# Experts of a mixture layer in blocks of 384 slots in place of 256, with the rounds of blocks written out

## The chip, the cores and the metric

The kernel runs on one core of a Trainium2 chip. TensorE multiplies matrices, VectorE and ScalarE work element by element, GpSimd and SyncE (SP) issue transfers. The time is the device time of one launch in microseconds, the median of several runs.

## What is computed

A graph of 3125 nodes with 256 features goes through two rounds of a graph layer and a mixture of experts, each with a layer norm ahead of it and a residual around it. The change touches the last of them, the second mixture of experts:

```python
def _L1_ffn_ref(x, Wr, br, ln_g, ln_b, W1, b1, W2, b2):
    logits = xt @ Wr + br                       # 3125 tokens, 8 experts
    probs = jax.nn.softmax(logits, axis=-1)
    top_p, top_idx = jax.lax.top_k(probs, TOP_K)        # TOP_K = 2
    weights = top_p / top_p.sum(axis=-1, keepdims=True)
    xn = (xt - mu) * jax.lax.rsqrt(var + LN_EPS)
    xe = xn[None, :, :] * ln_g[:, None, :] + ln_b[:, None, :]
    h = jax.nn.gelu(jnp.einsum('end,edh->enh', xe, W1) + b1[:, None, :], approximate=False)
    y = jnp.einsum('enh,ehd->end', h, W2) + b2[:, None, :]
    ...
    out = (weights[:, :, None] * sel).sum(axis=1)
```

D is 256, the hidden width 1024. The first layer's mixture sends each token to one expert and keeps at most 489 tokens of each.

## The kernel before

The program is a row of fifteen stages with a barrier between them. The last five belong to the second graph layer's end and the second mixture: `last_edge_pass`, `again_stage`, `router_stage`, `experts_stage`, `combine_stage`.

`router_stage` gives each of the 6250 (token, expert) pairs a slot. The slots of an expert start at a new block of B1 slots, so an expert with n pairs takes n/B1 blocks, rounded up; `blk_expert` holds the expert of each block and `blk_used` the number of blocks in use. The tokens are scattered to `slots_in` (`g.XB`) by GpSimd.

`experts_stage` is used for both layers. In the first layer a block is an expert, with B0 = 512 slots. In the second it is a block of B1 = 256 slots; there are at least NB1_MIN = 25 and at most NB1 = 32 of them. For each block SP loads the slots and the expert's two weight matrices (1 MB each) into one of two buffers (`Y`, `Z`, by parity). Every factor is split into a high part and a low part, and each product is three matmuls (lines 2041 to 2043). In the order of the code, TensorE does for each of eight columns c of the hidden width:

- the first product (`ex_ph`): six matmuls with the slots as the moving side, B columns each;
- from c = 2 on the second product `second` for column c - 2 (`ex_py`): for each tile of 128 slots three matmuls of 256 columns; the last two of `second` follow behind the eighth column;
- behind the first product of column 2 the transposes of the next block's slots (`ex_px`).

ScalarE takes each column through the activation twice (`ex_hT`, `ex_h_hi`, lines 2105 and 2106) and makes the high parts of the weights (lines 2091, 2100); column c needs the PSUM bank that column c - 2 used. VectorE makes the low parts (`ex_h_lo` line 2160, `ex_w_lo` lines 2151, 2158), scales and splits the next block's slots in columns 4 to 6, and adds the bias to the result (line 2171), which GpSimd stores to `slots_out` (line 2007). Nothing but each engine's own order and semaphores sets the order of the work.

`rounds` issues the blocks. In the second layer blocks 0 to 23 are three iterations of an engine loop whose body holds eight blocks; block 24 stands behind it, and blocks 25 to 31 stand each within a test of `blk_used`. In the first layer six blocks are one iteration of a loop, and two follow.

`last_edge_pass` runs long before: GpSimd gathers table rows there, and SP meanwhile fills all slots with zeros (line 1346 on).

Of the kernel before, what the change touches and what calls it, by code (L numbers as in the profile page):

```python
# [20 lines left out]
I32 = mybir.dt.int32  # L21
BF16 = mybir.dt.bfloat16
F32R = mybir.dt.float32r
ALU = mybir.AluOpType
ACT = mybir.ActivationFunctionType
AX = mybir.AxisListType

P = 128
N = 3125
D = 256  # L30
KD = D // P
NT = -(-N // P)
# [27 lines left out]
NE = 8  # L60
# [1 line left out]
FC = F // P  # L62
CAP = -(-5 * N // (4 * NE))
B0 = 512
B1 = 256
NB1 = (2 * N + NE * (B1 - 1)) // B1
NB1_MIN = -(-2 * N // B1)
assert T * P >= E0 + FILLS * N and CAP <= B0 and CHUNKS * CK == T and LANES * LC == T
# [40 lines left out]
def bcast(ap, axis, n):  # L109

    a = ap.unsqueeze(axis)
    shape = list(a.shape)
    shape[axis] = n
    return a.to_broadcast(shape)
# [1156 lines left out]
def last_edge_pass(nc, g):  # L1271
# [17 lines left out]
    ends = lambda q: CUTS[q + 1] - 1 + LAG  # L1289
    trash = NB1 * B1  # L1290
    table = g.Gtabs[1]
# [5 lines left out]
    with ExitStack() as ctx:  # L1297
        sb = lambda n, s, d=F32: ctx.enter_context(nc.sbuf_tensor("le_" + n, s, d))
# [20 lines left out]
        @block.gpsimd  # L1319
        def _(pool):  # L1320
            unsorted = pool.value_load(g.unsorted[0:1, 0:1], min_val=0, max_val=E)

            def fetch(tiles):
                for tile in tiles:
                    k = tile % RING
                    if tile % 4 == 0:
                        if tile >= RING:
                            pool.wait_ge(s_mm, (tile - RING) // 4 + 1)
                        pool.sem_inc(s_turn, 1)
                    pool.indirect_dma_start(ring[:, k, :], None, table,  # L1330
                                            bass.IndirectOffsetOnAxis(g.relI[:, tile:tile + 1], axis=0)).then_inc(s_g[k // 4], 16)

            fetch(range(SURE * CK))
            with pool.If(unsorted > 0):
                fetch(range(SURE * CK, T))

        @block.sync
        def _(sp):
            sp.dma_start(g.Xsave.rearrange("(t p) d -> p t d", p=P), g.X[:]).then_inc(s_save, 16)
            sp.dma_start(gw[:], g.Wr.rearrange("(k p) e -> p k e", p=P)).then_inc(s_ld, 16)  # L1340
            sp.dma_start(gb[:], g.br.partition_broadcast(P)).then_inc(s_ld, 16)

            rows = g.XB[0:trash, :].rearrange("(r p) d -> p r d", p=P)
            n = 0
            for r in range(0, trash // P, 16):
                sp.dma_start(rows[:, r:r + 16, :], bcast(g.zrow[:], 1, 16)).then_inc(s_out, 16)
                n += 16
            rows = g.YB[NB1_MIN * B1:NB1 * B1, :].rearrange("(r p) d -> p r d", p=P)
            sp.dma_start(rows, bcast(g.zrow[:], 1, (NB1 - NB1_MIN) * B1 // P)).then_inc(s_out, 16)
            sp.wait_ge(s_out, n + 16)  # L1350
            sp.wait_ge(s_save, 16)
# [363 lines left out]
def router_stage(nc, g, which):  # L1715


    pre = f"rt{which}_"
    trash = NE * B0 if which == 0 else NB1 * B1
    with ExitStack() as ctx:  # L1720
        sb = lambda n, s, d=F32: ctx.enter_context(nc.sbuf_tensor(pre + n, s, d))
# [6 lines left out]
        run = sb("run", [P, NT, NE])  # L1728
        mx = [sb("mx0", [P, NT]), sb("mx1", [P, NT])]
        low = sb("low", [P, NT]); a = sb("a", [P, NT]); b = sb("b", [P, NT]); c = sb("c", [P, NT])  # L1730
        rtok = sb("rtok", [P, NT]); rtok_i = sb("rtok_i", [P, NT], I32)
        nblk = sb("nblk", [P, NE]); nblk_i = sb("nblk_i", [P, NE], I32); ends = sb("ends", [P, NE]); onesr = sb("onesr", [P, NT])
        start = sb("start", [P, NE]); blk = sb("blk", [1, NB1, NE]); blkn = sb("blkn", [1, NB1])
        slot = sb("slot", [P, 2, NT], I32)
        ps_t = [ctx.enter_context(nc.psum_tensor(f"{pre}t{k}", [P, 512], F32)) for k in range(4)]
# [73 lines left out]
        def _(dve):  # L1809
            step = Steps(dve, s_dve)  # L1810
# [52 lines left out]
            if which == 0:  # L1863
                step(dve.tensor_scalar(start[:], g.iota[:, 0:NE], float(B0), -1.0, ALU.mult, ALU.add))
            else:

                step(dve.tensor_scalar(nblk_i[:], run[:, NT - 1, :], float(B1 - 1), None, ALU.add))
                step(dve.tensor_scalar(nblk_i[:], nblk_i[:], B1.bit_length() - 1, None, ALU.arith_shift_right))
                step(dve.tensor_copy(nblk[:], nblk_i[:]))
                step(dve.tensor_tensor_scan(ends[:], onesr[:, 0:NE], nblk[:], 0.0, ALU.mult, ALU.add))  # L1870
                step(dve.tensor_tensor(start[:], ends[:], nblk[:], ALU.subtract))
                step(dve.tensor_scalar(start[:], start[:], float(B1), -1.0, ALU.mult, ALU.add))

                step(dve.tensor_tensor(blk[:], bcast(ends[0:1, :], 1, NB1), bcast(g.iota[0:1, 0:NB1], 2, NE), ALU.is_le))
                step(dve.tensor_reduce(blkn[:], blk[:], AX.X, ALU.add))
                step(dve.tensor_scalar(blkn[:], blkn[:], float(NE - 1), None, ALU.min))
                step(dve.tensor_copy(g.blk_expert[:], blkn[:]))
                step(dve.tensor_copy(g.blk_used[:], ends[0:1, NE - 1:NE]))
# [27 lines left out]
def experts_stage(nc, g, which):  # L1906
# [5 lines left out]
    B, NB = (B0, NE) if which == 0 else (B1, NB1)  # L1912
# [6 lines left out]
    with ExitStack() as ctx:  # L1919
        sb = lambda n, s, d=F32: ctx.enter_context(nc.sbuf_tensor(pre + n, s, d))  # L1920
# [34 lines left out]
        def rounds(eng, body, ahead=0):  # L1955


            sure = NB - 2 if which == 0 else NB1_MIN // 8 * 8
            used = None if which == 0 else eng.value_load(g.blk_used[0:1, 0:1], min_val=0, max_val=NB1)
            turn = 3 if which == 0 else 4  # L1960
            with eng.Fori(0, sure // 2 // turn) as j:
                for m in range(turn):
                    i = j * turn + m
                    body(i * 2, i, 0, False)
                    body(i * 2 + 1, i, 1, False)
            for n in range(sure, NB):
                if which == 0 or n < NB1_MIN + ahead:
                    body(n, n // 2, n % 2, n == NB - 1)
                else:
                    with eng.If(used > n - ahead):  # L1970
                        body(n, n // 2, n % 2, n == NB - 1)
# [4 lines left out]
        @block.sync  # L1976
        def _(sp):
            sp.dma_start(b1r[:], b1.rearrange("e (c p) -> (e c) p", p=P)).then_inc(s_c, 16)
            sp.dma_start(b2b[:], b2.partition_broadcast(P)).then_inc(s_c, 16)
            if which == 1:  # L1980
                sp.dma_start(lnr[:, 0, :], g.ln_g.rearrange("e (k p) -> (e k) p", p=P)).then_inc(s_c, 16)
                sp.dma_start(lnr[:, 1, :], g.ln_b.rearrange("e (k p) -> (e k) p", p=P)).then_inc(s_c, 16)

            def load(n, i, par, last):
                e = expert(sp, n)

                sp.wait_ge(s_tr, n + 1)
                sp.dma_start(xb[par], g.XB[bass.ds(n * B, B), :].rearrange("(s p) d -> p s d", p=P)).then_inc(s_xb[par], 16)

                sp.wait_ge(s_w1l, n * NG + NG)  # L1990
                sp.dma_start(w1[par], W1[bass.ds(e, 1)].rearrange("a (k p) f -> p (a k) f", p=P)).then_inc(s_w1[par], 16)
                sp.wait_ge(s_w2l, n * NG + NG)
                sp.dma_start(w2[par], W2[bass.ds(e, 1)].rearrange("a (c p) d -> p (a c) d", p=P)).then_inc(s_w2[par], 16)
                if which == 1 and isinstance(n, int) and n >= NB1_MIN:

                    sp.wait_ge(s_w2[par], 16 * i + 16)


            rounds(sp, load, 1)
# [19 lines left out]
        def _(pe):  # L2019
# [55 lines left out]

            transposes(0, 0)
            rounds(pe, products)

        @block.scalar
# [290 lines left out]
def build(nc, ins, out):  # L2370

    with ExitStack() as top:
# [48 lines left out]
        with nc.sbuf_tensor("Y1", [P, NT, D], F32) as g.Y:  # L2421
            stage(nc, g, router_stage, 0)
            stage(nc, g, experts_stage, 0)
            stage(nc, g, combine_stage, 0)
        with ExitStack() as rg:
# [5 lines left out]
            stage(nc, g, again_stage)  # L2431
        g.Y = sb("Y3", [P, NT, D])
        stage(nc, g, router_stage, 1)
        stage(nc, g, experts_stage, 1)
        stage(nc, g, combine_stage, 1)
# [27 lines left out]
```

## Time and profile before

| | |
|---|---|
| median of 3 runs | 3018.44 us (3014.19 to 3020.1) |
| the profiled execution's own time | 3018.6 us |
| its span, first to last instruction | 3016.6 us |
| second layer's expert stage, first constants to last store | 2488 to 2926 us of the span |
| first layer's expert stage, first product to last store | 844 to 1036 us of the span |
| mean granted TensorE clock over the span | 0.682 of 2.4 GHz |

Times in rows are microseconds from the span's start. TensorE is PE in them, VectorE DVE, ScalarE ACT, GpSimd POOL. A matmul's own time in a row is longer than its distance to the next, since they overlap.

### The profile page before, as it was taken

The page shows a single profiled execution, that of the slowest core. Times are in us where ns is not written, and L with a number is a line of the kernel's source. Part 1 is how long each engine was busy: PE and PEld are TensorE (multiplying, and loading weights), DVE is VectorE, ACT ScalarE, POOL GpSimd, SP SyncE. Part 2 cuts the span into 40 slices and gives each one's busy share as a digit, 9 for nine tenths or more (in the row PEclk, how much of TensorE's full clock was granted, in tenths as well). Part 3 has the DMA queues.
Part 4 walks back from the last instruction along what each step waited for, and adds up shares of the span by engine and source line. Part 5 has one row for each costly group of instructions (what it writes and reads, how often), then busy time and mean ns, then how long its engine had stood idle before and what let it go on. Part 6 is the DMA issues. An engine that isn't in the chain of part 4 may idle for free. (4 is left out here: it accounts for less than half of the span.)

```text
span 3016.6 us, 36862 instructions
## 1 busy us (share of the span) xinstructions
PE 1716.8 (57%) x9758; PEld 1186.2 (39%) x9758; DVE 1518.4 (50%) x4439; ACT 925.0 (31%) x2310; POOL 1401.2 (46%) x1479
## 2 busy tenths in 40 slices
PE   3466666662389709935765664344444307898970
PEld 2233333321378607813433332111111107888860
DVE  4466666658156485523333332232333406787863
ACT  1233333332155304421211112010111006776750
POOL 0577777720300130067777774777777260000016
PEclk9655555555589859957787876555555558999995
DMA  3344444422153113544455547433333125454544
GB/s 107 100 110 111 111 110 111 110 78 68 49 184 126 51 59 131 191 146 146 147 161 159 157 150 261 144 105 106 106 105 105 45 87 206 171 201 162 198 135 122
DMA packets 249611, 386.93 MB, mean 128 GB/s; under 512 B 48364, under 2 KB 191394, under 8 KB 249113
## 3 DMA queue, kind: packets, MB, share of 16 engines
q0 software_dynamic: 70704, 196.84, 22.4%
q1 hardware_dynamic: 178680, 187.49, 18.7%
q8 instruction: 91, 1.49, 0.2%
q14 instruction: 136, 1.11, 0.1%
HBM read 285.37 MB, written 99.46 MB: 128 GB/s over the span
## 5 line engine op out<-in xcount | busy, mean ns | idle before, releaser
L712 POOL DMA_INDIRECT ga_ring<-h_table,srcI x416 | 406.5, 977 | 221.8 <-issue 221.8
L1330 POOL DMA_INDIRECT le_ring<-rel_table,relI x416 | 393.5, 946 | 156.4 <-issue 156.4
L1081 POOL DMA_INDIRECT ep_ring<-rel_table,relI x416 | 398.1, 957 | 144.8 <-issue 141.5
L1238 DVE TENSOR_TENSOR ACC<-ACC,ep_B 128x64 f32 x416 | 92.3, 222 | 343.8 <-PE ep_B L1185 290.0
L1548 DVE TENSOR_TENSOR ACC<-ACC,le_B 128x64 f32 x416 | 92.3, 222 | 333.9 <-PE le_B L1444 282.5
L1430 PE MATMUL le_A<-le_ring,le_hot 128*32 128x256 f32 x832 | 112.3, 633 | 231.9 <-DMA le_ring<-rel_table,relI 192.4
L2041 PE MATMUL ex_py<-ex_w_lo,ex_h_hi 128*128 128x256 f32 x720 | 213.3, 296 | 15.9 <-DVE ex_h_lo L2160 15.0
L1175 PE MATMUL ep_A<-ep_ring,ep_hot 128*32 128x256 f32 x832 | 88.6, 507 | 219.1 <-DMA ep_ring<-rel_table,relI 195.0
L2041 PE MATMUL ex_ph<-ex_x_lo,ex_w_hi 128*128 128x256 f32 (+1 forms) x592 | 189.7, 320 | 34.9 <-ACT ex_h_hi L2106 14.8
L2105 ACT ACTIVATE ex_hT<-ex_ph,ex_b1c 128x256 f32<-128x256 f32 (+1 forms) x296 | 154.4, 521 | 170.3 <-PE ex_ph L2043 169.6
L2042 PE MATMUL ex_py<-ex_w_hi,ex_h_lo 128*128 128x256 f32 x720 | 204.3, 284 | 0.0
L2043 PE MATMUL ex_py<-ex_w_hi,ex_h_hi 128*128 128x256 f32 x720 | 204.2, 284 | 0.0
L2160 DVE TENSOR_TENSOR ex_h_lo<-ex_hT,ex_h_hi 128x256 fp32r<-128x256 f32 (+1 forms) x296 | 142.0, 480 | 108.8 <-ACT ex_h_hi L2106 108.2
L2042 PE MATMUL ex_ph<-ex_x_hi,ex_w_lo 128*128 128x256 f32 (+1 forms) x592 | 185.3, 313 | 0.0
L2043 PE MATMUL ex_ph<-ex_x_hi,ex_w_hi 128*128 128x256 f32 (+1 forms) x592 | 184.4, 311 | 0.0
L2007 POOL DMA_DIRECT2D slots_out<-Y x19 | 13.8, 725 | 348.4 <-DVE Y L2171 335.1
L1374 ACT ACTIVATE le_part<-le_A 128x256 f32<-128x256 f32 x104 | 39.8, 382 | 433.7 <-PE le_A L1430 433.7
L1127 ACT ACTIVATE ep_part<-ep_A 128x256 f32<-128x256 f32 x104 | 39.9, 384 | 402.7 <-PE ep_A L1175 402.7
L856 PE MATMUL ga_A<-ga_ring,ga_hot 128*32 128x264 f32 x832 | 115.3, 647 | 76.0 <-DVE ga_ring L945 72.1
L2106 ACT ACTIVATE ex_h_hi<-ex_ph,ex_b1c 128x256 fp32r<-128x256 f32 (+1 forms) x296 | 154.0, 520 | 0.0
L2041 PEld LDWEIGHTS ex_py<-ex_w_lo,ex_h_hi 128*128 128x128 f32 x720 | 138.4, 192 | 29.5 <-DVE ex_h_lo L2160 27.7
L2042 PEld LDWEIGHTS ex_py<-ex_w_hi,ex_h_lo 128*128 128x128 f32 x720 | 138.5, 192 | 1.6
(379 smaller groups left out, 4475.9 us busy)
## 6 DMA issues: line engine op xcount, KB each, us to landing
Y<-in_L_ffn_W SPq DMA_DIRECT2D x30, 1024.0 KB
Z<-in_L_ffn_W SPq DMA_DIRECT2D x30, 1024.0 KB
rel_table<-rg_rows SPq DMA_DIRECT2D x25, 1024.0 KB
rel_table<-Z SPq DMA_DIRECT2D x25, 1024.0 KB
slots_in<-zrow SPq DMA_DIRECT2D x6, 2048.0 KB, 10.7
Y<-in_L_ffn_w SPq DMA_DIRECT2D x8, 1024.0 KB
Z<-in_L_ffn_w SPq DMA_DIRECT2D x8, 1024.0 KB
ga_ring<-h_table,srcI POOLq DMA_INDIRECT x416
```

What stands on the lines that cost most here:

```text
L712: pool.indirect_dma_start(ring[:, k, :], None, g.Htab, bass.IndirectOffsetOnAxis(g.srcI[:, tile:tile + 1], axis=0)).then_inc(s_g[k // CK], 16)
L856: ins = nc.tensor.matmul(ps_A[k % 2][j * WIN:(j + 1) * WIN, 0:HROW], hot[:, s, t, :], ring[:, s * CK + t, :], start=True, stop=True)
L1081: pool.indirect_dma_start(ring[:, k, :], None, table, bass.IndirectOffsetOnAxis(g.relI[:, tile:tile + 1], axis=0)).then_inc(s_g[k // 4], 16)
L1238: dve.tensor_tensor(acc, acc, b[:, :, j * WIN:(j + 1) * WIN], ALU.add).then_inc(s_acc, 1)
L1330: pool.indirect_dma_start(ring[:, k, :], None, table, bass.IndirectOffsetOnAxis(g.relI[:, tile:tile + 1], axis=0)).then_inc(s_g[k // 4], 16)
L1430: ins = nc.tensor.matmul(ps_A[k % 2][j * WIN:(j + 1) * WIN, 0:D], hot[:, s, 4 * k + j, :], ring[:, s * CK + 4 * k + j, :], start=True, sto ...
L2041: nc.tensor.matmul(out, left[0], right[1], start=first, stop=False)
L2042: nc.tensor.matmul(out, left[1], right[0], start=False, stop=False)
L2043: return nc.tensor.matmul(out, left[0], right[0], start=False, stop=last)
L2105: nc.scalar.activation(hT[:, c % 2, :], ps_h[c % 2][:, 0:B], func, bias=bias).then_inc(s_act, 1)
L2106: nc.scalar.activation(h_hi[:, c, :], ps_h[c % 2][:, 0:B], func, bias=bias).then_inc(s_hh, 1)
L2160: dve.tensor_tensor(h_lo[:, c, :], hT[:, c % 2, :], h_hi[:, c, :], ALU.subtract).then_inc(s_hl, 1)
```

## The change

B1 becomes 384, and with it NB1 = 24 and NB1_MIN = 17. `rounds` has no loop any more; blocks 0 to 16 are written out (on SP 0 to 17), and the others, up to 23, stand within the test of `blk_used`. In the first layer all eight blocks are written out. The number of an expert's blocks can't be got by a shift with 384, so the router counts the multiples of 384 that lie below n. The zeros are written in six transfers of 12 row groups in place of four of 16.

```diff
-B1 = 256
+B1 = 384
...
-            for r in range(0, trash // P, 16):
-                sp.dma_start(rows[:, r:r + 16, :], bcast(g.zrow[:], 1, 16)).then_inc(s_out, 16)
+            for r in range(0, trash // P, 12):
+                sp.dma_start(rows[:, r:r + 12, :], bcast(g.zrow[:], 1, 12)).then_inc(s_out, 16)
...
-                step(dve.tensor_scalar(nblk_i[:], run[:, NT - 1, :], float(B1 - 1), None, ALU.add))
-                step(dve.tensor_scalar(nblk_i[:], nblk_i[:], B1.bit_length() - 1, None, ALU.arith_shift_right))
-                step(dve.tensor_copy(nblk[:], nblk_i[:]))
+                step(dve.tensor_scalar(fills[:], g.iota[:, 0:MOST], float(B1), None, ALU.mult))
+                step(dve.tensor_tensor(over[:], bcast(run[:, NT - 1, :], 2, MOST), bcast(fills[:], 1, NE), ALU.is_gt))
+                step(dve.tensor_reduce(nblk[:], over[:], AX.X, ALU.add))
...
-            sure = NB - 2 if which == 0 else NB1_MIN // 8 * 8
             used = None if which == 0 else eng.value_load(g.blk_used[0:1, 0:1], min_val=0, max_val=NB1)
-            turn = 3 if which == 0 else 4
-            with eng.Fori(0, sure // 2 // turn) as j:
-                for m in range(turn):
-                    i = j * turn + m
-                    body(i * 2, i, 0, False)
-                    body(i * 2 + 1, i, 1, False)
-            for n in range(sure, NB):
+            for n in range(NB):
                 if which == 0 or n < NB1_MIN + ahead:
                     body(n, n // 2, n % 2, n == NB - 1)
```

TensorE before, at the end of the loop's body in the second layer: the last product of the eighth block, the loop's branch, and the first product of the block behind the loop.

```order
L2041 MATMUL ex_py<-ex_w_lo,ex_h_hi 128x256
L2042 MATMUL ex_py<-ex_w_hi,ex_h_lo 128x256
L2043 MATMUL ex_py<-ex_w_hi,ex_h_hi 128x256
L1961 REGISTER_ALU
L1961 COMPARE_AND_BRANCH
L2041 MATMUL ex_ph<-ex_x_lo,ex_w_hi 128x256
L2042 MATMUL ex_ph<-ex_x_hi,ex_w_lo 128x256
```

After the change TensorE's stage begins with the constants' transposes, those of block 0 and its first product, and no instruction of a loop stands between them; blocks follow each other in the same way up to block 16.

```order
L2015 MATMUL ex_ph<-ident,ex_b1r 128x64
L2018 MATMUL ex_ph<-ident,ex_lnr 128x16 x2
L2030 MATMUL ex_px<-ident,Y 128x128 x6
L1959 TENSOR_LOAD blk_used
L1959 ISA x2
L2035 MATMUL ex_ph<-ex_x_lo,ex_w_hi 128x384
L2036 MATMUL ex_ph<-ex_x_hi,ex_w_lo 128x384
L2037 MATMUL ex_ph<-ex_x_hi,ex_w_hi 128x384
```

The branch and its register operation are gone, the transposes of a block are six where they were four, and a matmul of the first product has 384 columns.

ScalarE before, at the head of the loop's body: the loop's entry, the block's expert, and a load of the activation table ahead of each of the first two kinds of work.

```order
L1961 UNCONDITIONAL_BRANCH
L1961 ISA
L1974 TENSOR_LOAD blk_expert
L1974 ISA x2
L2095 ISA
L2099 ISA
L2100 ACT_TABLE_LOAD
L2100 ACTIVATE ex1_w2_hi<-Y3 128x512
L2101 REGISTER_ALU
L2103 REGISTER_ALU
L2105 ISA
L2105 ACT_TABLE_LOAD
```

ScalarE after, at the same place, which runs once:

```order
L1968 TENSOR_LOAD blk_expert
L1968 ISA x2
L2094 ACTIVATE ex1_w2_hi<-Y3 128x512
L2099 ISA
L2099 ACT_TABLE_LOAD
L2099 ACTIVATE ex1_hT<-ex1_ph0,ex1_b1c 128x384
L2100 ACTIVATE ex1_h_hi<-ex1_ph0,ex1_b1c 128x384
```

One table load is left of the two, and it stands in block 0 alone.

## Rows read from the trace of the kernel before

**Rows 1.** The page: busy time and share of the span.

```profile
PE 1716.8 (57%) x9758; PEld 1186.2 (39%) x9758; DVE 1518.4 (50%) x4439; ACT 925.0 (31%) x2310; POOL 1401.2 (46%) x1479
```

**Rows 2.** Timeline of POOL, second layer: start, duration, instruction, idle time before it.

```profile
2524.36 0.77 POOL L2007 DMA_DIRECT2D slots_out<-Y  x1 [34.51 <-DVE Y L2171]
...
2619.87 0.71 POOL L2007 DMA_DIRECT2D slots_out<-Z  x1 [12.60 <-DVE Z L2171]
2643.44 0.71 POOL L2007 DMA_DIRECT2D slots_out<-Y  x1 [22.86 <-DVE Y L2171]
...
2926.46 0.71 POOL L2007 DMA_DIRECT2D slots_out<-Y  x1 [12.94 <-DVE Y L2171]
2934.09 1.04 POOL L2201 DMA_INDIRECT Z<-slots_out,gslot  x1 [6.92 <-PEq L2187]
```

**Rows 3.** Windows: length; busy time and count of PE, PEld, DVE, ACT, POOL; clock; DMA.

```profile
2623.80:2633.00 9.20, 8.06 (x38) 7.78 (x39) 3.26 (x6) 4.79 (x10) 0.00 (x0) 0.53 0.14 55
2633.00:2737.00 104.00, 96.90 (x764) 92.21 (x763) 87.30 (x184) 79.46 (x183) 4.96 (x7) 1.00 0.53 179
...
843.00:1035.00 192.00, 190.01 (x1208) 170.60 (x1208) 117.80 (x201) 111.25 (x188) 5.37 (x7) 0.99 0.33 114
```

**Rows 4.** Timeline of PE, second layer: block 0, a turn, and block 9.

```profile
2503.68 0.58 PE L2041 MATMUL ex_ph<-ex_x_lo,ex_w_hi 128*128 128x256 f32 x1 [3.67 <-DVE ex_w_lo L2151]
...
2617.94 0.28 PE L2043 MATMUL ex_py<-ex_w_hi,ex_h_hi 128*128 128x256 f32 x1
2623.84 0.58 PE L2041 MATMUL ex_ph<-ex_x_lo,ex_w_hi 128*128 128x256 f32 x1 [5.63 <-issue]
...
2642.32 0.28 PE L2041 MATMUL ex_ph<-ex_x_lo,ex_w_hi 128*128 128x256 f32 x1
...
2642.92 0.28 PE L2043 MATMUL ex_ph<-ex_x_hi,ex_w_hi 128*128 128x256 f32 x1
2643.59 0.39 PE L2041 MATMUL ex_ph<-ex_x_lo,ex_w_hi 128*128 128x256 f32 x1 [0.39 <-ACT ex_h_hi L2106]
...
2644.41 0.60 PE L2036 MATMUL ex_px<-ident,Y 128*128 128x128 f32 x4
2644.77 0.36 PE L2041 MATMUL ex_py<-ex_w_lo,ex_h_hi 128*128 128x256 f32 x1
...
2653.44 0.38 PE L2041 MATMUL ex_py<-ex_w_lo,ex_h_hi 128*128 128x256 f32 x1 [0.52 <-DVE ex_h_lo L2160]
```

**Rows 5.** Timeline of POOL, first layer: two stores with three between them.

```profile
918.67 0.75 POOL L2007 DMA_DIRECT2D slots_out<-Y  x1 [22.92 <-DVE Y L2171]
...
1013.65 0.75 POOL L2007 DMA_DIRECT2D slots_out<-Y  x1 [23.01 <-DVE Y L2171]
```

**Rows 6.** Timeline of PE, first layer: eight transposes, and matmuls of 512 columns.

```profile
897.11 1.03 PE L2036 MATMUL ex_px<-ident,Z 128*128 128x128 f32 x8
897.90 0.36 PE L2041 MATMUL ex_py<-ex_w_lo,ex_h_hi 128*128 128x256 f32 x1
...
899.41 0.40 PE L2041 MATMUL ex_ph<-ex_x_lo,ex_w_hi 128*128 128x512 f32 x1
...
900.57 0.39 PE L2043 MATMUL ex_ph<-ex_x_hi,ex_w_hi 128*128 128x512 f32 x1
```

**Rows 7.** Groups by form: count, busy time, mean ns of one, idle time before.

```profile
L2105 ACT ACTIVATE ex_hT<-ex_ph,ex_b1c 128x256 f32<-128x256 f32 x232 | 110.2, 475 | 93.1 <-PE ex_ph L2043 93.1
L2160 DVE TENSOR_TENSOR ex_h_lo<-ex_hT,ex_h_hi 128x256 fp32r<-128x256 f32 x232 | 97.7, 421 | 49.9 <-ACT ex_h_hi L2106 49.3
L2160 DVE TENSOR_TENSOR ex_h_lo<-ex_hT,ex_h_hi 128x512 fp32r<-128x512 f32 x64 | 44.3, 692 | 58.9 <-ACT ex_h_hi L2106 58.9
L2105 ACT ACTIVATE ex_hT<-ex_ph,ex_b1c 128x512 f32<-128x512 f32 x64 | 44.1, 689 | 77.1 <-PE ex_ph L2043 76.5
```

**Rows 8.** Windows in the last edge pass, while SP writes zeros and later.

```profile
1870.00:1940.00 70.00, 27.19 (x154) 7.77 (x152) 17.22 (x68) 5.36 (x14) 52.94 (x57) 0.50 0.63 209
1940.00:2010.00 70.00, 27.04 (x150) 7.82 (x146) 20.03 (x82) 5.65 (x16) 52.95 (x57) 0.50 0.37 105
```

More of the change, by code:

```diff
@@ L1731, in router_stage @@
         rtok = sb("rtok", [P, NT]); rtok_i = sb("rtok_i", [P, NT], I32)
-        nblk = sb("nblk", [P, NE]); nblk_i = sb("nblk_i", [P, NE], I32); ends = sb("ends", [P, NE]); onesr = sb("onesr", [P, NT])
+        MOST = -(-N // B1)
+        nblk = sb("nblk", [P, NE]); fills = sb("fills", [P, MOST]); over = sb("over", [P, NE, MOST]); ends = sb("ends", [P, NE]); onesr = sb("onesr", [P, NT])
         start = sb("start", [P, NE]); blk = sb("blk", [1, NB1, NE]); blkn = sb("blkn", [1, NB1])
```

## The prediction

> **What bounds the kernel now.** I began with the page's busy shares: TensorE is the busiest engine at 1716.8 us of the 3016.6 us span [rows 1]. That is an average over fifteen stages and says nothing about this change, so the next view was the timeline of GpSimd in the second layer's expert stage, where GpSimd does nothing but store one block's result after another and so serves as a clock of the blocks. The first store starts at 2524.36 us and the last at 2926.46 us, with 29 stores in all [rows 2]. From the first to the eighth there are seven intervals in 95.51 us, 13.65 us each. The eighth to the ninth takes 23.57 us. All 28 intervals are 402.10 us. If 26 of them are 13.65 us (354.9 us), the two long ones hold 47.2 us. So a turn of the loop, which comes after blocks 7 and 15, costs about 10 us more than a plain block, twice: 20 us in sum (402.10 - 28 x 13.65 = 19.9).
>
> What is a plain block's 13.65 us made of? The windows give it: in 104 us between two turns TensorE is busy 96.9 us, VectorE 87.3 us and ScalarE 79.5 us, at a granted clock of 1.00 [rows 3]. TensorE leads, with waits in it. TensorE's timeline of one block shows them [rows 4]: the last product of column 1 starts at 2642.92 us and the first of column 2 only at 2643.59 us, 0.67 us later where the pitch is 0.12 us (it waits for ScalarE's `h_hi`); near the block's end, at 2653.44 us, `second` has idled 0.52 us for VectorE's `h_lo`. Since the plain blocks are of one length, each has both.
>
> In the first layer the same code runs with 512 slots in a block: the stores there come at a distance of (1013.65 - 918.67)/4 = 23.75 us [rows 5], and TensorE is busy 190.0 of 192 us [rows 3]. So the code with larger blocks has nearly no waits. That layer is the second point of my scale.
>
> **How many blocks.** The second layer's routing sends 6250 pairs to eight experts. Evaluating the reference on its own inputs gives 166, 286, 702, 1280, 2107, 18, 619 and 1072. In blocks of 256 that is 1+2+3+5+9+1+3+5 = 29, as the trace shows [rows 2]. In blocks of 384 it is 1+1+2+4+6+1+2+3 = 20. No count lies within 80 of a boundary of 384, so rounding on the chip can't shift it. Slots worked on rise from 7424 to 7680 (+3.4%); sets of weights loaded and split fall from 29 to 20.
>
> **A plain block of 384, term by term.**
> - The first product of a column has `x` as the moving side: 48 matmuls of 384 columns. At 256 columns the pitch is (2642.92 - 2642.32)/5 = 0.120 us [rows 4]; at 512 it is (900.57 - 899.41)/5 = 0.232 us [rows 6]. At 2.4 GHz the columns alone are 0.107 and 0.213 us, so 0.013 and 0.019 us come on top. 384 columns are 0.160 us, with a top between the two: 0.173 to 0.179 us. I take 0.174. 48 x 0.174 = 8.35 us.
> - `second`: three slot tiles in place of two, 8 x 3 x 3 = 72 matmuls of 256 columns, unchanged in form: 72 x 0.120 = 8.64 us.
> - What is left over in a block: at 256, 13.65 - 96 x 0.120 = 2.13 us; at 512, 23.75 - 48 x 0.232 - 96 x 0.120 = 1.09 us. At 256 it divides into four transposes with the slower first product behind them, 0.44 us; the wait at column 2 with its slower first product, 0.65 us; and the rest, the waits at the block's end, some 1.05 us. The transposes are six now: eight take 897.90 - 897.11 = 0.79 us [rows 6], four 0.36 us [rows 4], so six with the product behind them are 0.66 us.
> - The wait at column 2 is the chain of two activations against one column of TensorE. The chain grows with the slots: an activation takes 475 ns at 256 and 689 ns at 512 [rows 7], 107 ns more at 384, so the chain grows by about 0.26 us, the column of six matmuls by 6 x 0.054 = 0.32 us. The wait shrinks a little, to some 0.53 us.
> - The waits at the end are VectorE's: its order puts `x_hi` and `w_lo` ahead of the late `h_lo`. Per block it is busy 87.3/104 x 13.65 = 11.5 us. At 384 eight `h_lo`, four scalings and two `x_lo` grow by 135 ns each (421 to 692 ns over 256 columns [rows 7]), and one more result tile of 0.42 us comes: 13.8 us in a block of 18 us, 0.76 in place of 0.84. Two columns of TensorE at the end take 2 x (1.04 + 1.08) = 4.2 us instead of 2.9 us, while VectorE's work between them grows by about 0.5 us. I take these waits as gone.
> - Sum: 8.35 + 8.64 + 0.66 + 0.53 = 18.18 us. Bounds: with no wait at all 17.65 us; with both kinds of wait at the size of 256 (8.35 + 8.64 + 0.66 + 0.65 + 1.05), 19.35 us. The plain middle between 13.65 and 23.75 is 18.7 us.
>
> The Trainium skill ("TensorE: Matmul & The Clock Gate", section "Back-to-back issue gap") gives N/2.4 + 2.5 ns for an isolated matmul at full clock: 162.5 ns at 384 columns, which would take 48 x 11.5 ns x 20 = 11 us more off, and end at 2958 us. By it 512 columns would be 215.8 ns and 256 columns 109.2 ns; the rows show 232 and 120 ns. The rows decide here, and the sum above doesn't use the page's figure.
>
> **The loop turns.** At the turn TensorE's last matmul starts at 2617.94 us and the next one at 2623.84 us; the clock granted between 2623.8 and 2633 us is 0.53, the lower level of 1.2 GHz, after it had stood idle [rows 3, 4]. 5.6 us of standing, about 4.3 us lost to the lower clock and a table load: the 10 us found above. Written out, the rounds have no backward branch and no table load but the one in block 0. Nothing else covered these waits, since all engines stand there. Is straight code supplied fast enough? The first pass through the loop body (blocks 1 to 7) and blocks 24 to 28, which stand behind the loop, are straight code that runs for the first time, and the first seven intervals are 13.65 us each, while the total leaves no more for the others [rows 2]. In the first layer the loop has one iteration, so nothing there turns: 0.
>
> **The start.** Block 0 begins at 2503.68 us [rows 4] at the lower clock. Its slots are 384 KB in place of 256 KB (128 KB, 0.6 us at the 209 GB/s of [rows 8], and less where nothing else is moved: 0.4 us); six transposes instead of four at half clock (0.5 us); VectorE's six operations ahead of the first `w_lo` grow by 135 ns each (0.8 us). Together +1.7 us (0 to 3). Block 0 itself grows by the plain 18.18 - 13.65 = 4.5 us; the part run at the lower clock is counted in time, and so stays as it is.
>
> **The end.** From the last store to the first gather of the next stage are 2934.09 - 2926.46 = 7.63 us [rows 2]. Within it lie the store's landing and the skipping of three guarded blocks, which become four longer ones. I take +1.0 us (0 to 2.5, a third of 7.63). A rule of the Trainium skill ("Runtime: NRT & Kernel Launch", section "Instruction fetch mechanics"), that a taken branch out of the fetched window stalls for a fetch, speaks against the guards; by it the fourth skip costs up to the same 2.5 us, and the result would be 2971 us.
>
> **Costed at nothing.** Zeroing grows from 8192 + 1792 to 9216 + 2688 rows, 2 MB more, on SP's queue during the last edge pass. GpSimd's gathers set that stage's pace: it issues 57 in each 70 us whether DMA moves 209 or 105 GB/s [rows 8]. Without that cover 2 MB at 105 GB/s would be 19 us. The router's three small VectorE operations turn into three others, one of 72 elements, and two get 64 elements shorter: under 0.2 us.
>
> **Sum**, against the profiled execution's 3018.6 us (its span is 3016.6 us; the median of the runs is 3018.44 us, so it stands for it): 28 intervals of 402.1 us become 19 x 18.18 = 345.4 us, -56.7; block 0 +4.5; start +1.7; end +1.0. In all -49.5 us: 2969 us.
>
> **Rivals.**
> - The waits stay. VectorE's or ScalarE's order still makes TensorE wait at the end of a block. The rows of 256 speak for it, TensorE's 190.0 of 192 us at 512 against. At 19.35 us per block the 19 intervals and block 0 add 20 x 1.17 = 23 us: 2992 us; at the plain middle 2979 us.
> - A block is cheaper still: the wait at column 2 vanishes as in the first layer. 17.65 us: -11 us, 2958 us. For it: TensorE shows no idle time between columns at 512. Against: the 1.09 us left over at 512 are more than the eight transposes' 0.79 us.
> - Slower: instruction supply. 20 blocks of longer straight code, each run once, might stall at intervals, where the loop turned only twice. It decides from 49.5/19 = 2.6 us per block, half of one turn's 5.6 us of standing; at 5.6 us per block it is 2969 + 106 = 3075 us. Blocks 1 to 7 and 24 to 28 at 13.65 us speak against it; so does the first layer, whose blocks are each run once.
> - The change doesn't do what it says: 23 or more blocks rather than 20 would bring 3 x 18.18 = 55 us and end at 3024 us. The counts rule it out unless the routing on the chip differs.
>
> **Chances.** Forecast, 2963 to 2975 us: 0.55. Waits stay wholly or in part, 2975 to 2993: 0.20. Cheaper, 2953 to 2963: 0.18. Supply stalls or more blocks: 0.07, of which 0.02 above 3024 and 0.01 within 6 us of 3018. The range 2958 to 2985 leaves out the lower part of the cheaper case, the upper end of the waits' case and the last case, some 0.19. A change of under 0.2% (6 us) is about what a measurement of this kernel can't tell from none. Faster 0.97, same 0.01, slower 0.02.
>
> **What would show it.** 20 stores on GpSimd in the second layer's stage, evenly 18.1 us apart (17.65 to 19.35) with no interval above 20 us; the granted clock at 1.00 from some 10 us after the stage's start to its end; matmuls of 128x384 at a pitch of 0.174 us; waits of `second` for `h_lo` near zero, those for `h_hi` one per block; one table load in the stage; 57 gathers per 70 us as before. The prediction is wrong if an interval holds a standstill of all engines, if the pitch at 384 is that of 512, or if another stage has moved by more than 3 us.

## The result and the profile after

The changed kernel takes 2965.36 us (median of four runs, 2962.93 to 2969.21) against 3018.16 us before (median of four runs): a ratio of 0.9828, interval 0.9811 to 0.9845. The prediction was 2969 us in a range of 2958 to 2985. In the profiled execution the span is 2965.6 us in place of 3016.6.

GpSimd's timeline in the second layer's expert stage answers to [rows 2]: start, duration, instruction, idle time ahead of it.

```profile
2528.88 0.81 POOL L2001 DMA_DIRECT2D slots_out<-Y  x1 [40.52 <-DVE Y L2165]
2546.63 0.78 POOL L2001 DMA_DIRECT2D slots_out<-Z  x1 [16.94 <-DVE Z L2165]
...
2855.31 0.76 POOL L2001 DMA_DIRECT2D slots_out<-Y  x1 [17.42 <-DVE Y L2165]
2873.44 0.74 POOL L2001 DMA_DIRECT2D slots_out<-Z  x1 [17.38 <-DVE Z L2165]
2883.24 1.03 POOL L2195 DMA_INDIRECT Z<-slots_out,gslot  x1 [9.05 <-PEq L2181]
```

There are 20 stores, 344.56 us from the first to the last: 18.13 us in the mean, the longest 18.48 us. No interval holds a standstill. From the last store to the next stage's first gather it is 9.80 us, where it was 7.63.

TensorE's timeline in block 1 answers to [rows 4]: the end of column 1, the start of column 2, and further down two products of 384 columns.

```profile
2528.32 0.34 PE L2037 MATMUL ex_ph<-ex_x_hi,ex_w_hi 128*128 128x384 f32 x1
2528.96 0.41 PE L2035 MATMUL ex_ph<-ex_x_lo,ex_w_hi 128*128 128x384 f32 x1 [0.29 <-ACT ex_h_hi L2100]
2529.21 0.34 PE L2036 MATMUL ex_ph<-ex_x_hi,ex_w_lo 128*128 128x384 f32 x1
...
2540.27 0.34 PE L2035 MATMUL ex_ph<-ex_x_lo,ex_w_hi 128*128 128x384 f32 x1
...
2541.14 0.33 PE L2037 MATMUL ex_ph<-ex_x_hi,ex_w_hi 128*128 128x384 f32 x1
```

The pitch at 384 columns is (2541.14 - 2540.27)/5 = 0.174 us. The wait at column 2 costs 0.64 - 0.17 = 0.47 us, and its slower first product 0.08 us more. For TensorE's matmuls the waits view of that stage (total, times, longest) holds this wait, once per block, and block 0's. The one for `h_lo`, 15.0 us in 29 waits before, is not in it.

```profile
PE ex_ph L2035 <- ACT ex_h_hi L2100: 6.3, 20, 0.7
PE ex_ph L2035 <- DVE ex_x_lo L2140: 4.4, 1, 4.4
```

The windows answer to [rows 3] and [rows 8]: two of the last edge pass, and the expert stage from where the clock is full.

```profile
1870.00:1940.00 70.00, 26.98 (x150) 8.05 (x154) 17.24 (x68) 5.38 (x14) 52.94 (x57) 0.50 0.69 238
1940.00:2010.00 70.00, 27.39 (x154) 7.84 (x146) 19.59 (x81) 5.59 (x15) 52.94 (x57) 0.50 0.36 105
2513.00:2875.00 362.00, 352.89 (x2493) 346.34 (x2492) 268.95 (x494) 244.57 (x471) 15.11 (x20) 1.00 0.42 149
```

GpSimd issues 57 gathers in 70 us as before, though 238 GB/s are moved where it was 209: the larger zeroing is hidden. TensorE's clock is granted in full for all 362 us, and TensorE is busy 97% of them, where it was 93% between two turns [rows 3].

The branches that each engine takes at the stage's end (count: shortest/median/longest in ns, first and last start), in the changed kernel:

```profile
L1964 POOLq COMPARE_BRANCH  x5: 38/45/50, 2876.3 to 2876.9; - x5
L1964 ACTq COMPARE_BRANCH  x4: 45/48/50, 2868.5 to 2869.3; - x4
L1964 PEldq COMPARE_BRANCH  x4: 1373/3115/3497, 2870.3 to 2878.4; - x4
L1964 DVEq COMPARE_BRANCH  x4: 56/60/63, 2871.9 to 2872.8; - x4
```

and TensorE's in the kernel before, at the end and at the two turns:

```profile
L1970 PEldq COMPARE_BRANCH  x3: 356/3373/3422, 2923.9 to 2927.8; - x3
L1961 PEldq COMPARE_BRANCH  x2: 6117/6126/6134, 2617.3 to 2736.5; - x2
```

The skips over the four unused blocks cost TensorE up to 3.5 us each, from 2870.3 to 2881.6 us, while the other engines take theirs in 0.06 us or less. The next stage's first gather starts 1.7 us behind the last of them, so in the changed kernel the stage's end waits for TensorE's branches, one behind the other. Before the change the last of three branches ended at 2931.2 us and the gather started 2.9 us later; what it waited for there is taken up further down. At a turn TensorE's branch back took 6.13 us.

### The profile page after: what moved, and what is told of

Its sections match the earlier page's. It is cut to its first block and busy times, and to the rows that moved or that the text cites. A ratio compares the mean times of both kernels' runs of the same rounds, so it can differ in the third digit from the quotient of the medians.

```text
span 2965.6 us, 34011 instructions
## 1 busy us (share of the span) xinstructions
PE 1696.4 (57%) x9380; PEld 1177.7 (40%) x9380; DVE 1460.7 (49%) x4242; ACT 864.7 (29%) x2088; POOL 1395.5 (47%) x1470
## 5 line engine op out<-in xcount | busy, mean ns | idle before, releaser
L2154 DVE TENSOR_TENSOR ex_h_lo<-ex_hT,ex_h_hi 128x384 fp32r<-128x384 f32 (+1 forms) x224 | 133.3, 595 | 133.9 <-ACT ex_h_hi L2100 133.8
L2099 ACT ACTIVATE ex_hT<-ex_ph,ex_b1c 128x384 f32<-128x384 f32 (+1 forms) x224 | 137.3, 613 | 191.9 <-PE ex_ph L2037 190.0
L2035 PE MATMUL ex_ph<-ex_x_lo,ex_w_hi 128*128 128x384 f32 (+1 forms) x448 | 162.5, 363 | 15.9 <-DVE ex_x_lo L2140 9.0
L2036 PE MATMUL ex_ph<-ex_x_hi,ex_w_lo 128*128 128x384 f32 (+1 forms) x448 | 159.9, 357 | 0.0
L2037 PE MATMUL ex_ph<-ex_x_hi,ex_w_hi 128*128 128x384 f32 (+1 forms) x448 | 159.2, 355 | 0.0
L2037 PEld LDWEIGHTS ex_py<-ex_w_hi,ex_h_hi 128*128 128x128 f32 x736 | 140.2, 190 | 0.0
```

The lines of the kernel that those rows point to most:

```text
L2035: nc.tensor.matmul(out, left[0], right[1], start=first, stop=False)
L2036: nc.tensor.matmul(out, left[1], right[0], start=False, stop=False)
L2037: return nc.tensor.matmul(out, left[0], right[0], start=False, stop=last)
L2099: nc.scalar.activation(hT[:, c % 2, :], ps_h[c % 2][:, 0:B], func, bias=bias).then_inc(s_act, 1)
L2154: dve.tensor_tensor(h_lo[:, c, :], hT[:, c % 2, :], h_hi[:, c, :], ALU.subtract).then_inc(s_hl, 1)
```

## The experiments

Each kernel's ratio stands against the kernel before on the same chip. Times with "one execution" beside them are a single measurement.

**Each edit alone.** Blocks of 384 slots with the loops kept:

```diff
-            for n in range(NB):
+            sure = NB - 2 if which == 0 else NB1_MIN // 8 * 8
+            turn = 3 if which == 0 else 4
+            with eng.Fori(0, sure // 2 // turn) as j:
+                ...
+            for n in range(sure, NB):
```

> Blocks of 384 slots, with the engine loops kept (two iterations of eight blocks, then blocks 16 to 23). My theory (the two edits add up, a turn costs the same at either size): store intervals of 18.14 us as in the changed kernel, but for one, from the eighth store to the ninth, of 18.14 + 9.9 = 28.0 us; the end after the last store stays at 9.8 us. Time 2965.4 + 10 = 2975 us. Rival (a turn's cost grows with the bytes of the body or with the slots): that one interval is 30 us or more, and the time 2978 us or more. Second rival (the loop also made plain blocks slow): intervals other than 18.14 us.

Measured: 2975.37 us against 3019.75 us, ratio 0.9856 (0.984 to 0.9873). GpSimd's timeline around the turn:

```profile
2650.30 0.74 POOL L2008 DMA_DIRECT2D slots_out<-Z  x1 [17.05 <-DVE Z L2172]
2677.20 0.76 POOL L2008 DMA_DIRECT2D slots_out<-Y  x1 [26.16 <-DVE Y L2172]
2695.34 0.74 POOL L2008 DMA_DIRECT2D slots_out<-Z  x1 [17.38 <-DVE Z L2172]
```

The interval at the turn is 26.90 us, the plain ones are 18.14 us: the turn costs 8.8 us, 1.1 us less than expected, and there is no sign of a price that grows with the block.

Blocks of 256 slots, written out (the rounds' loop as in the changed kernel, all else as before):

> Blocks of 256 slots, with the rounds written out, nothing else. My theory: 28 intervals of 13.65 us and none longer, 29 stores, 7.6 us from the last store to the first gather; the two turns' 20 us go, so 3018.2 - 20 = 2998 us, and up to 1.3 us less for the table load that is gone from block 0. Rival (instruction supply): with 25 unguarded blocks in a row some intervals stretch, and the time stays above 3003 us. Rival (the gain belongs to the block size alone): 3018 us.

Measured: 3000.21 us, ratio 0.9934 (0.9918 to 0.9951), 19.5 us off. Its 28 intervals sum to 382.17 us, 13.65 us in the mean, the longest 14.01 us; the end took 7.63 us. Rows from GpSimd's timeline, at the place where the first turn was:

```profile
2621.97 0.71 POOL L2000 DMA_DIRECT2D slots_out<-Z  x1 [12.94 <-DVE Z L2164]
2635.60 0.71 POOL L2000 DMA_DIRECT2D slots_out<-Y  x1 [12.92 <-DVE Y L2164]
```

So straight code of 25 blocks in a row is supplied without a stall, and the two edits are told apart: at 256 slots writing out brings 19.5 us, and from there the size brings 3000.2 - 2965.4 = 35 us; by the other way the size brings 44.4 us and writing out 10, since a loop over blocks of 384 has one turn only.

**What a turn's price is made of.** The loop kept at 256 slots, its body four blocks instead of eight (`turn = 3 if which == 0 else 2`):

> Blocks of 256 slots, the loop kept, with a body of four blocks in place of eight: six iterations, so five turns in place of two. My theory (a turn has a fixed price, that of fetching the body's start and of TensorE's lower clock after the standstill): five intervals of 23.6 us, all others 13.65 us; time 3018 + 30 = 3048 us. Rival (the price goes with the length of the body): five intervals of 18.6 us, time 3023 us. Rival (a shorter body is kept by the engines and need not be fetched): no long interval, 2998 us.

Measured: 3009.71 us (one execution), with five turns. None of the three expectations had it. The turns' intervals and TensorE's branches there:

```profile
2570.00 0.71 POOL L2007 DMA_DIRECT2D slots_out<-Z  x1 [12.86 <-DVE Z L2171]
2584.94 0.71 POOL L2007 DMA_DIRECT2D slots_out<-Y  x1 [14.22 <-DVE Y L2171]
```

```profile
L1961 PEldq COMPARE_BRANCH  x5: 207/212/238, 2567.5 to 2791.1; - x5
```

A turn costs 14.94 - 13.65 = 1.29 us, which is the length of one of the two table loads of ScalarE that the body's head holds (1283 ns each). That it is this load is read from its length; no run takes the load out and keeps the loop. TensorE's branch takes 0.21 us. My theory of a fixed price fell; the rival that a short body needn't be fetched was right on the branch and had left out the table loads. With a body of six blocks (`turn = 3`):

> Blocks of 256 slots, engine loops with a body of six blocks, 600 matmuls: four iterations, three turns. The bodies of 400 and of 504 matmuls cost about 1.3 us per turn, that of 800 10 us. Theory (the limit lies between 504 and 800; no run yet says where): if below 600, three intervals of about 23 us and 3000.2 + 28 = 3028 us; if above, three of 14.9 us and 3004 us. Rival (no limit, but a price that grows with the body's length): intervals in between, 17 to 20 us, and TensorE's branch 2 to 5 us.

Measured: 3023.17 us (one execution), three intervals of 20.3 to 20.6 us. Neither case of the theory came, and the rival's 17 to 20 us only nearly, without its branch of 2 to 5 us: TensorE's branch is as short as with four blocks.

```profile
L1961 PEldq COMPARE_BRANCH  x3: 215/226/230, 2594.4 to 2771.9; - x3
```

The timeline at the first turn shows where the time goes. ScalarE stands 2.06 us without an instruction ahead of the first table load, and TensorE then waits for it. VectorE stands longer: its `ex_w_lo` reads what ScalarE had finished at 2597.5 us, and starts at 2602.13 us.

```profile
2595.56 1.28 ACT L2100 ACT_TABLE_LOAD   x1 [2.06 <-issue]
...
2599.69 0.39 PE L2041 MATMUL ex_ph<-ex_x_lo,ex_w_hi 128*128 128x256 f32 x1 [3.02 <-ACT ex_h_hi L2106]
2602.13 0.69 DVE L2158 TENSOR_TENSOR ex_w_lo<-Y,ex_w_hi 128x512 fp32r<-128x512 f32 x1 [5.99 <-ACT ex_w_hi L2100]
```

With a body of four blocks VectorE's idle time at this place was 0.60 us and ScalarE's none. In the 9 us behind 2600 us the granted clock was 0.62. So the price is not TensorE's alone. With eight blocks TensorE's branch stalls, with six only other engines do, with four none to speak of. The Trainium skill ("Runtime: NRT & Kernel Launch", section "Instruction fetch mechanics") has a rule for it: a small window of instructions, refilled in order, and a stall where a taken branch leaves it. The rows agree with 6.13 us for TensorE's branch at 800 matmuls in the body and 0.22 us at 600; the fetch itself is in no view, so that it is the cause is argued and not shown. How the 6.8 us of a turn with six blocks divide between ScalarE, VectorE and the lower clock was not separated.

The same short body with 384 slots (the kernel with loops, `turn = 3 if which == 0 else 2`):

> Blocks of 384 slots in engine loops with a body of four blocks: four iterations, three turns. The body of four blocks of 256 cost 1.29 us per turn and TensorE's branch 0.21 us, the body of eight 10 us and 6.13 us. New theory (a branch back is cheap where TensorE still holds its target, and the limit lies between the 400 matmuls of the one body and the 800 of the other): with 504 matmuls the turn costs 1.3 us, the table load, so 2965.4 + 3 x 1.3 = 2969 us. Rival (the limit lies between 400 and 504, or what counts is the share of DMA at that moment): three intervals of 27 us, 2965.4 + 3 x 8.8 = 2992 us.

Measured: 2967.18 us, ratio 0.9833 (0.9816 to 0.9849), against 2963.34 us, 0.9819 (0.9802 to 0.9835), of the changed kernel in the same set. The theory held: three intervals of 19.46 us, 1.33 us per turn. A loop with a body of four blocks keeps some 60% of what writing out brings over the body of eight (ratios 0.9856, 0.9833 and 0.9819), and stays 3.8 us behind.

The changed kernel once more, as the measure of this set:

> The changed kernel once more, as the measure for the other kernels of this set. All theories: 2965 us within 4, 19 intervals of 18.14 us, 9.8 us at the end.

It took 2963.34 us, with intervals of 18.14 us and 9.95 us at the end.

**Where the block size has its best.** Blocks of 512 slots, written out (`B1 = 512`, zeros by 16):

> Blocks of 512 slots, written out. The counts give 1+1+2+3+5+1+2+3 = 18 blocks. Theory (a plain block takes what it takes in the first layer): 17 intervals of 23.75 us, the stage's blocks 18 x 23.75 = 428 us against 20 x 18.14 = 363 us, so 2965 + 65 = 3030 us, and 384 lies between two worse sizes. Rival (Gelu and the scaling make TensorE wait at 512): 24.5 us or more and 3043 us or more.

Measured: 3028.40 us (one execution), 18 stores, 23.84 us apart. 384 slots lie between two worse sizes, counted with the intervals of written-out blocks: 29 x 13.65 = 396 us, 20 x 18.14 = 363 us, 18 x 23.84 = 429 us. A block of 512 takes what it takes in the first layer [rows 5], and only two blocks fewer than with 384 are needed.

**What is left in a plain block.** Three PSUM banks for the first product in the second layer, in the changed kernel and, for the second run, at 256 slots written out:

```diff
-                    pe.wait_ge(s_hh, n * FC + (c + 1))
+                    if n * FC + c >= HB:
+                        pe.wait_ge(s_hh, n * FC + (c + 3 - HB))
...
-                        ins = product(ps_h[c % 2][:, 0:B], ...
+                        ins = product(ps_h[(n * FC + c) % HB][:, 0:B], ...
```

> The changed kernel with three PSUM banks in place of two for the first product in the second layer, so that column 2 of a block needn't wait for column 0 to leave its bank. My theory (the one wait left in a plain block is that bank's): intervals of 17.65 us, the waits of TensorE for h_hi gone, 2965.4 - 20 x 0.49 = 2956 us. Rival (the chain of ScalarE and VectorE is the limit, and the wait moves behind column 2, where the second product needs h_lo): 18.14 us as before, now with waits for h_lo, and 2965 us.

Measured: 2951.15 us, ratio 0.9774 (0.9758 to 0.979). Plain intervals are 17.60 us, and TensorE's waits for `h_hi` are gone from the waits view. That is 12.2 us under the changed kernel of the same set.

> Blocks of 256 slots, written out, with three PSUM banks for the first product. Theory (at 256 the waits at the block's end are VectorE's own work and don't depend on the bank): the wait of 0.65 us at column 2 goes, the waits for h_lo stay, intervals of 13.0 us, 3000 - 29 x 0.65 = 2981 us. Rival (VectorE and ScalarE are full at 256, so the time moves to the end of the block): 13.6 us and 3000 us. Rival (both kinds of wait come from the one delay at column 2, so both go): 12.0 us and 2952 us.

Measured: 2978.41 us (one execution), intervals of 13.01 us. The theory held to 0.01 us per block, and the other wait stays, 29 times:

```profile
PE ex_py L2035 <- DVE ex_h_lo L2155: 15.5, 29, 0.8
```

It is 15.5 us in sum, as it was 15.0 us before. So the wait at the end of a block of 256 doesn't come from the bank; the larger block takes it away.

**The stage's end.** The tests nested, so that an engine leaves by one branch:

```diff
+            def guarded(n):
+                if n < NB:
+                    with eng.If(used > n - ahead):
+                        body(n, n // 2, n % 2, n == NB - 1)
+                        guarded(n + 1)
```

> The changed kernel, but the tests of the number of blocks in use are nested, each within the one before, so that an engine that is through with block 19 takes one branch to the end of the stage and not four. My theory (at the stage's end TensorE's four taken branches of about 3.3 us each, one behind the other, are what the barrier waits for, and not the store's landing): from the last store to the first gather 6.1 to 7.5 us in place of 9.8 us; 2965.4 - 3 = 2962 us; intervals of 18.14 us unchanged. Rival (the store's landing and GpSimd's drain set the end): 9.8 us as before and 2965 us. Rival (a branch's price goes with its distance): 9.8 us as before too, with one branch of 13 us on TensorE.

Measured: 2963.18 us, ratio 0.9813 (0.9797 to 0.983). TensorE's branches at the end, and GpSimd's last store and next gather:

```profile
L1962 PEldq COMPARE_BRANCH  x1: 3588/3588/3588, 2867.4 to 2867.4; - x1
```

```profile
2870.57 0.74 POOL L2005 DMA_DIRECT2D slots_out<-Z  x1 [17.02 <-DVE Z L2169]
2879.04 1.03 POOL L2199 DMA_INDIRECT Z<-slots_out,gslot  x1 [7.73 <-PEq L2185]
```

One branch of 3.59 us stands for the four. It ends at 2871.0 us, 0.4 us behind the last store, and the end of the stage is 8.47 us and not 6.1 to 7.5. So something else sets it now, the store and GpSimd's own way out as far as can be seen. The gain of 1.3 us is not in the medians, which are 2963.18 us here and 2963.34 us for the changed kernel in the other set, and the end of the kernel with separate tests and a body of four blocks is 8.17 us.

Two runs already shown settle what the end waits for. At 256 slots written out the three skips are cheaper, and TensorE's last branch ends at 2910.1 us; last store, first gather and that branch:

```profile
2908.78 0.71 POOL L2000 DMA_DIRECT2D slots_out<-Y  x1 [12.94 <-DVE Y L2164]
2916.41 1.04 POOL L2194 DMA_INDIRECT Z<-slots_out,gslot  x1 [6.91 <-PEq L2180]
L1963 PEldq COMPARE_BRANCH  x1: 3047/3047/3047, 2907.0 to 2907.0; - x1
```

The branch ends 1.3 us behind the last store here and 4.7 us behind it in the kernel before, and the end is 7.63 us in both: with three skips TensorE's branches are hidden. With four separate ones they are not. Counted from the last store, they end at 8.1 us in the changed kernel and at 6.3 us with the body of four blocks at 384 slots, and the gather follows 1.7 and 1.8 us later, at 9.80 and 8.17 us. What remained open is why one skip takes 0.3 us and another 3 us or more.

> Three banks and nested tests together. My theory: intervals of 17.65 us and 8.5 us from the last store to the first gather (the nested tests alone gave 8.47 us in place of 9.80), so 2956 - 1.3 = 2954 us. Rival (the wait moves): 18.14 us and 2964 us.

Measured: 2949.00 us, ratio 0.9775 (0.9759 to 0.9791), intervals of 17.60 us, 7.21 us at the end where three banks alone have 9.51 us. It is the lowest median here, but its ratio can't be told from that of three banks alone.

## Why the prediction held, and the step that missed

- **The bound and the count.** TensorE with its waits bounded the blocks, and 20 blocks came. Right. One count lies nearer to a boundary than the prediction says: 702 is 66 below 768, not 80 or more. It did not matter.
- **The plain block.** 18.18 us were forecast, 18.13 us came. The terms hold one by one: pitch 0.174 us at 384 columns, the wait at column 2 with its slower product 0.55 us against 0.53, no wait at the block's end. The 0.53 was luck in part: with the growths that the prediction itself gives, 0.26 us of chain and 0.32 us of column, 0.65 us shrink to 0.59. The bank runs show that the two waits are separate, as the sum had them. The estimate of 162.5 ns for 384 columns from the Trainium skill's formula for an isolated matmul ("TensorE: Matmul & The Clock Gate", section "Back-to-back issue gap") isn't borne out by the measured 174 ns.
- **The turns.** 20 us for two, shown by the run that writes out at 256 slots: 19.5 us. The rival of instruction supply failed there, at 25 blocks in a row. The split of a turn into 5.6 us of standing and 4.3 us of lower clock and table load was read from rows; the runs with bodies of four blocks have turns of 1.3 us, the length of one table load.
- **The start.** +1.7 us forecast. Block 0 began 2503.94 - 2503.68 = 0.3 us later, but the stage's first matmul 1.3 us earlier (2493.21 against 2494.49 us), so +1.5 us. The first store then came 24.94 us after block 0's start, and 20.68 before: +4.3 us against 4.5.
- **The end.** This is the mis-sized term. +1.0 us was taken, 9.80 - 7.63 = +2.2 us measured. The prediction priced the fourth skip as partly hidden in the store's landing. The three skips before were hidden, as the run at 256 slots written out shows; the fourth made TensorE's branches the last thing waited for, 8.1 us behind the last store in place of 4.7. The estimate by the Trainium skill's rule of taken branches ("Runtime: NRT & Kernel Launch", section "Instruction fetch mechanics"), up to +2.5 us, was nearer.
- **Zeroing and router's operations** cost nothing that can be seen: 57 gathers per window as before.
- **The sum.** 344.56 - 402.10 = -57.5 us, +4.3, +1.5, +2.2: -49.5 us, what was forecast. That it is met to the tenth is luck: the end's +1.2 us is made up by intervals that fell 0.8 us more than forecast, and by 0.2 us each in block 0 and at the start.
- **Ahead of the stage.** The profile's span fell by 51.0 us: 1.3 us of it lie ahead of the stage, which I hadn't seen coming. The runs show where they come from in part. The router's first VectorE operation waits 9.36 us at the barrier in place of 11.18 us, and this goes with the loops and not with the block size: with loops at 384 slots it waits 10.93 us, written out at 256 slots 9.25 us. The other kernels divide in the same way.

```profile
2395.33 0.36 DVE L1821 TENSOR_REDUCE rt_mx<-gate_logits 128x25 f32<-128x200 f32 x1 [10.93 <-PEq L101]
2401.78 0.36 DVE L1820 TENSOR_REDUCE rt_mx<-gate_logits 128x25 f32<-128x200 f32 x1 [9.25 <-PEq L101]
```

How a loop in a later stage lengthens this barrier is not shown. The rest of what lies ahead of the stage differs between executions of one kernel: in the changed kernel's second profile block 0 starts at 2499.70 us, 4.2 us earlier than in the first. So the medians' difference of 52.8 us, and of 56.2 us in the second set, is not explained to the last microseconds by the stage's terms.

What stayed open: how the turn's price with a body of six blocks divides between the engines, why skips of equal blocks take TensorE 0.3 to 3.6 us, and what differs ahead of the stage.

## What to carry to other kernels

Where blocks are padded to a size, two costs are set against each other: count the blocks from the data for each size, and take a block's time from terms (pitch times matmuls, plus the waits of its chain). A larger block may remove waits that a smaller one has: VectorE's busy share fell from 0.84 to 0.74 here, and the waits for it were gone. Before a loop is written out, see whether a shorter body does: what costs at its turn are engines that stand without an instruction behind the branch, and table loads at its head. A chain of separate tests at a stage's end is hidden as long as it ends before the last store's own way out.

## What the runs showed of the hardware

A branch back took TensorE 6.13 us with 800 matmuls in the body of 256-slot blocks, 5.25 us with 1008 at 384 slots, and 0.21 to 0.24 us with 400 to 600. A branch forward over an unused block of 384 slots took it 1.4 to 3.5 us in the changed kernel, the other engines 0.04 to 0.06 us; with loops at 384 slots the first such branch took 0.3 us. After a turn's standstill the granted clock was 0.53 for 9.2 us [rows 3]; with the body of four blocks it stayed full at the turns, and the interval grew by 1.29 us alone.
